# Attention on one core: weights, fixed rows and the first block of queries and keys made beside the preceding feed forward stage

## What was changed

The feed forward stage gets a partner, `beside`, called in every step. Attention's weights are loaded once the feed forward weights are split and are split themselves in steps 12 to 14; the fixed rows are made in step 13 and put into the stacks at once; q0 and k0 of chunk 0 are projected after steps 15 and 16, and their rows are made in steps 16 and 17 and go to memory and back. Behind the feed forward stage the first unit's scores come first, then q1 and k1, the second unit's scores, and the values. On GpSimd the clearing of v goes behind the bias additions, and buffers get new places: the probabilities and v where the feed forward weights were, the raw attention weights in that stage's raw buffer. `project` and the two row functions become methods and stay as they were.

```diff
--- before.py
+++ after.py
@@ Glu.tensor
             self.down(e, j)
+            if self.beside:
+                self.beside.beside_pe(e, j)
@@ Glu.scalar
+            if self.beside:
+                self.beside.beside_act(e, j)
+            elif self.hands and j == self.N - 2:
                 self.next.early_hi(e, 0)
-        if self.hands:
+        if self.hands and not self.beside:
             self.next.early_hi(e, 1)
-        elif not self.lends:
+        elif not (self.hands or self.lends):
             self.tail.final(self.tail.act, e, self.next and self.next.lead_act)
...
@@ Attention.__init__
+        self.pt = new("pT", [P, 2, 3, CHUNK])
+        self.p0, self.p1 = new("p0", [P, 3, 4, P]), new("p1", [P, 3, 4, SEQ])
+        self.v = new("v", [P, 4, self.PAIRS, 3 * HD])
+        assert a.off <= k.arena + Glu.FFN_LOW
+        a.off = k.arena + Glu.FFN_LOW
         self.st = [new(f"stack{i}", [P, KB, 4, CHUNK], F32R) for i in range(2)]
-        self.pt = new("pT", [P, 2, 3, CHUNK])
-        self.stH = new("rows_hi", [P, 2, CHUNK], F32R)
-        assert a.off == k.arena + Glu.FFN_LOW
         W = KB * HID
         self.wH, self.wL = new("w_hi", [P, 4 * W], F32R), new("w_lo", [P, 4 * W], F32R)
-        at = a.off
-        self.raw = new("w_raw", [P, 4 * W])
-        self.fix = [new(n, [64, CHUNK], t) for n, t in (("fix", F32), ("fix_hi", F32R), ("fix_lo", F32R))]
-        end, a.off = a.off, at
-        self.p0, self.p1 = new("p0", [P, 3, 4, P]), new("p1", [P, 3, 4, SEQ])
-        a.off = max(a.off, end)
-        self.v = new("v", [P, 4, self.PAIRS, 3 * HD])
-        self.mraw, self.mask, self.one = new("mask_raw", [P, P]), new("mask", [P, P], F32R), new("ident_r", [P, P], F32R)
...
+        assert a.off <= Glu.early_at(k)
+        a.off = Glu.ffn_raw_at(k)
+        self.raw, self.mraw = new("w_raw", [P, 4 * W]), new("mask_raw", [P, P])
+        assert a.off <= k.nc.sbuf_usable_end
+        own = Arena(k, tag)
+        own.off = k.gate_at
+        new = own.new
+        self.mask, self.one = new("mask", [P, P], F32R), new("ident_r", [P, P], F32R)
...
         acc = Arena(k, tag)
         acc.off = k.acc_at
+        self.fix = [acc.new(n, [64, CHUNK], t) for n, t in (("fix", F32), ("fix_hi", F32R), ("fix_lo", F32R))]
+        acc.off = k.acc_at
         self.oH, self.oL = acc.new("o_hi", [P, KB, CHUNK], F32R), acc.new("o_lo", [P, KB, CHUNK], F32R)
-        self.stL = acc.new("rows_lo", [P, 2, CHUNK], F32R)
+        self.stH, self.stL = acc.new("rows_hi", [P, 2, CHUNK], F32R), acc.new("rows_lo", [P, 2, CHUNK], F32R)
@@ Attention.sync
         self.prev.prev.freed(e)
+        e.wait_ge(self.prev.s_wH.sem, self.prev.s_wH.at(FFN_TILES))
+        e.wait_ge(self.prev.s_wL.sem, self.prev.s_wL.at(FFN_TILES))
         self.load(e)
         e.wait_ge(self.s_fix.sem, self.s_fix.at(2))
         for i in range(2):
             e.dma_start(self.fixed[i], self.fix[1 + i][:].bitcast(F32)).then_inc(self.s_kept.sem, 16)
         e.wait_ge(self.s_kept.sem, self.s_kept.at(32))
-        self.prev.freed(e)
@@ Attention.pool
         e.wait_ge(self.s_load.sem, self.s_load.at(16 * self.LOADS))
-        e.memset(self.v[:], 0.0).then_inc(self.s_one.sem, 1)
         for c in range(NCH - 1):
             bias(c)
+        self.prev.freed(e)
+        e.memset(self.v[:], 0.0).then_inc(self.s_one.sem, 1)
         divide(0)
@@ Attention
+    def project(self, e, name, c, bank):
+        k, which, kb = self.k, "qk".index(name[0]), int(name[1])
+        cols = slice(c * CHUNK, (c + 1) * CHUNK)
+        self.before.ready(e, c)
+        for b in range(KB):
+            wH, wL = (w[:, kb * P:(kb + 1) * P] for w in self.weight(which, b))
+            m = three(e, k.psum[:, bank, :], wH, wL, k.xH[:, b, cols], k.xL[:, b, cols], b == 0, b == KB - 1)
+        m.then_inc(self.s_in.sem, 1)
+
+    def beside_pe(self, e, j):
+
+        if j == 15:
+            e.wait_ge(self.s_wl.sem, self.s_wl.at(1))
+            self.project(e, "q0", 0, 4)
+        if j == 16:
+            self.project(e, "k0", 0, 7)
+        if j == 18:
+            e.wait_ge(self.s_lo.sem, self.s_lo.at(2))
@@ Attention.tensor
-        e.wait_ge(self.s_wl.sem, self.s_wl.at(1))
-        self.before.ready(e, NCH - 2)
+        e.wait_ge(self.s_fill.sem, self.s_fill.at(16 * 6 * KB))
+        scores(0)
+        self.project(e, "q1", 0, 3)
+        self.project(e, "k1", 0, 4)
+        scores(1)
         self.prev.taken(e, NCH - 1)
-        for i, name in enumerate(("q0", "k0", "q1", "k1")):
-            project(name, 0, i)
-        for p in range(2):
-            values(0, p, 4 + p)
-        e.wait_ge(self.s_fill.sem, self.s_fill.at(16 * 6 * KB))
-        e.wait_ge(self.s_lo.sem, self.s_lo.at(3))
-        scores(0)
-        scores(1)
+        values(0, 0, 5)
+        values(0, 1, self.BANK)
         for n in range(self.N):
             c, u = divmod(n, self.UNITS)
             if n + 2 < self.N:
                 scores(n + 2)
             job(c, u, 0)
+            if n == 0:
+                e.wait_ge(self.s_lo.sem, self.s_lo.at(4))
+                e.wait_ge(self.s_v.sem, self.s_v.at(1))
             turn(n)
@@ Attention
+    def beside_act(self, e, j):
+        if j == 12:
+            e.wait_ge(self.s_load.sem, self.s_load.at(16 * self.LOADS))
+            e.activation(self.wH[:, 0:W], self.raw[:, 0:W], ACT.Copy, scale=HD ** -0.5)
+        if j == 13:
+            e.activation(self.wH[:, W:], self.raw[:, W:], ACT.Copy).then_inc(self.s_wh.sem, 1)
+        if j == 16:
+            self.rows_hi(e, "q0", 0, 4)
+        if j == 17:
+            self.rows_hi(e, "k0", 0, 7)
+    def beside_dve(self, e, j):
+        if j == 13:
+            e.wait_ge(self.s_load.sem, self.s_load.at(16 * self.LOADS))
+            e.tensor_scalar(self.bqs[:], self.bq[:], HD ** -0.5, None, ALU.mult)
+            e.tensor_copy(self.mask[:], self.mraw[:])
+            e.tensor_copy(self.one[:], self.k.ident[:])
+            e.tensor_copy(self.fix[1][:], self.fix[0][:]).then_inc(self.s_fix.sem, 1)
+            e.wait_ge(self.s_fix.sem, self.s_fix.at(1))
+            e.tensor_tensor(self.fix[2][:], self.fix[0][:], self.fix[1][:].bitcast(F32),
+                            ALU.subtract).then_inc(self.s_fix.sem, 1)
+        if j == 14:
+            e.wait_ge(self.s_wh.sem, self.s_wh.at(1))
+            e.scalar_tensor_tensor(self.wL[:, 0:W], self.raw[:, 0:W], HD ** -0.5, self.wH[:, 0:W].bitcast(F32),
+                                   ALU.mult, ALU.subtract)
+            e.tensor_tensor(self.wL[:, W:], self.raw[:, W:], self.wH[:, W:].bitcast(F32),
+                            ALU.subtract).then_inc(self.s_wl.sem, 1)
+        if j == 16:
+            self.rows_lo(e, "q0", 0, 4)
+        if j == 17:
+            self.rows_lo(e, "k0", 0, 7)
@@ Attention.scalar
-            exps(n, 0)
-            exps(n, 1)
+        exps(0, 0)
+        exps(0, 1)
+        self.rows_hi(e, "q1", 0, 3)
+        self.rows_hi(e, "k1", 0, 4)
+        exps(1, 0)
+        exps(1, 1)
+        values_out(0, 0, 5)
+        values_out(0, 1, self.BANK)
         for n in range(self.N):
@@ Attention.vector
-        self.prev.freed(e)
-        for i, name in enumerate(("q0", "k0", "q1", "k1")):
-            rows_lo(name, 0, i)
-        for n in range(2):
-            first(n)
-            second(n)
+        first(0)
+        second(0)
+        self.rows_lo(e, "q1", 0, 3)
+        self.rows_lo(e, "k1", 0, 4)
+        first(1)
+        second(1)
         recip(0)
@@ program
-                parts[-2].hands = True
+                parts[-2].hands, parts[-2].beside = True, parts[-1]
```

More of the change, by code:

```diff
@@ L85, in __init__ @@
         self.accT = self.keep("accT", [P, KB, TOK])
+        self.gate_at = self.base
         self.gate = self.keep("gates", [NEXP, TOK])
@@ L508, in __init__ @@
     def __init__(self, k, tag, sizes, pack, gates, before, tail, handed=False):
-        self.prev = self.next = self.opening = None
+        self.prev = self.next = self.opening = self.beside = None
         self.handed, self.hands, self.guest, self.lends = handed, False, False, False
@@ L784, in scalar @@
                 tail.act(e, c, self.ACT_SLOTS[t])
-            if self.hands and j == self.N - 2:
+            if self.beside:
+                self.beside.beside_act(e, j)
+            elif self.hands and j == self.N - 2:
                 self.next.early_hi(e, 0)
-        if self.hands:
+        if self.hands and not self.beside:
             self.next.early_hi(e, 1)
-        elif not self.lends:
+        elif not (self.hands or self.lends):
             self.tail.final(self.tail.act, e, self.next and self.next.lead_act)
@@ L853, in vector @@
                 tail.choose(e, tc, tail.bank())
-            if self.hands and j == self.N - 2:
+            if self.beside:
+                self.beside.beside_dve(e, j)
+            elif self.hands and j == self.N - 2:
                 self.next.early_lo(e, 0)
         self.take(e, NCH * self.NG - 1)
-        if self.hands:
```

(47 more changed lines are left out.)

## The computation

```python
# stage 4, with n = layer norm of x (the transforms are folded into the weights beforehand)
x = x + 0.5 * ((silu(n @ Wg) * (n @ Wu)) @ Wd)          # 256 -> 1024 -> 256
# stage 5, with n = layer norm of the new x, 16 heads of 16 features
q, k, v = (split_heads(n @ W + b) for W, b in ((Wq, bq), (Wk, bk), (Wv, bv)))
attn = q @ k.T / sqrt(16) - slopes * (255 - arange(256))
attn = where(causal, attn, -huge)
x = x + merge_heads(softmax(attn) @ v) @ Wo + bo
```

## Baseline

| | |
|---|---|
| time, median of 3 | 2008.93 us (2002.93 to 2014.77) |
| profiled execution | 2008.52 us, its span 2006.6 us |
| TensorE matmul (PE) busy | 1839.1 us, 92% of the span |
| VectorE (DVE) busy | 1371.1 us, 68% |
| ScalarE (ACT) busy | 936.4 us, 47% |
| GpSimd (POOL) busy | 577.5 us, 29% |
| DMA | 146.39 MB, mean 73 GB/s |

### One profiled run, no edit

The page is one execution under the profiler, slowest core; times in us unless marked ns, Lnnn a source line. Parts: engine busy times, 40 slices in busy tenths (PEclk is TensorE's granted clock), DMA queues, the critical chain, the costliest instruction groups (busy, mean ns, idle before and its releaser), DMA issues.

```text
span 2006.6 us, 26187 instructions
## 1 busy us (share of the span) xinstructions
PE 1839.1 (92%) x9417; PEld 1398.8 (70%) x9417; DVE 1371.1 (68%) x1867; ACT 936.4 (47%) x1776; POOL 577.5 (29%) x383
## 2 busy tenths in 40 slices
PE   7999899999796997998769999999999969998898
PEld 5888688887343543544337888888888856776787
DVE  6666756577899999899986556566674545665533
ACT  3432323333776675776424333233343327887322
POOL 1000604000577776786730000000000114554000
PEclk9999999999898998999899999999999987999899
DMA  4332253210221221123202223131130035552100
GB/s 187 87 94 65 83 154 114 64 62 18 69 74 59 63 69 53 63 67 99 72 24 87 67 86 101 64 103 63 64 102 1 1 85 102 113 111 52 41 13 22
DMA packets 84186, 146.39 MB, mean 73 GB/s; under 512 B 13848, under 2 KB 23704, under 8 KB 83544
## 3 DMA queue, kind: packets, MB, share of 16 engines
q1 hardware_dynamic: 84056, 144.72, 25.1%
HBM read 130.38 MB, written 14.29 MB: 72 GB/s over the span
## 4 chain that ended last, share of the span: by engine, by line
PE 72%; DVE 14%; issue 6%; ACT 5%; DMA 1%; SPq 1%; POOL 0%; DVEq 0%; ACTq 0%; POOLq 0%
PE psum L160 19%; PE psum L161 18%; PE psum L162 18%; DVE scan_state L1545 5%; PE psum L1379 5%; PE psum L1273 2%; PE psum L1908 2%; PE psum L1300 1%; DVE scan_state L1552 1%; PE psum L1359 1%; PE psum L1887 1%; DVE moe_hidden_lo L844 1%; ACT psum L1479 1%; ACT attn_p L2040 1%; PE psum L1925 1%
## 5 line engine op out<-in xcount | busy, mean ns | idle before, releaser
L1156 POOL TENSOR_TENSOR scan_state<-scan_delta_u,scan_B_rows 128x1024 f32<-128x1024 f32 x127 | 299.6, 2368 | 143.1 <-PE psum L1379 127.0
L160 PE MATMUL psum<-xnT_hi,moe_w_hi 128*128 128x512 f32 x800 | 318.2, 398 | 6.9 <-DVE xnT_lo L463 5.0
L161 PE MATMUL psum<-xnT_lo,moe_w_hi 128*128 128x512 f32 x800 | 315.8, 395 | 0.0
L162 PE MATMUL psum<-xnT_hi,moe_w_lo 128*128 128x512 f32 x800 | 313.4, 392 | 0.0
L773 ACT ACTIVATE moe_hidden<-psum 128x512 f32<-128x512 f32 x200 | 119.5, 598 | 374.7 <-PE psum L162 374.7
L1545 DVE TENSOR_TENSOR_SCAN scan_state<-psum,scan_state 128x1024 f32<-128x1024 f32 x128 | 292.2, 2283 | 2.3 <-ACT psum L1479 2.0
L821 DVE TENSOR_TENSOR moe_gated_up<-moe_gate_rows,psum 128x512 f32<-128x512 f32 x184 | 126.6, 688 | 211.7 <-PE psum L162 127.7
L1379 PE MATMUL psum<-scan_state,ident 128*128 128x512 f32 x512 | 255.9, 624 | 0.0
L160 PE MATMUL psum<-moe_w_hi,moe_hidden_hi 128*128 128x256 f32 x800 | 230.8, 288 | 18.3 <-DVE moe_hidden_lo L844 17.4
L411 POOL TENSOR_SCALAR rstd<-mean_var 128x2 f32<-128x2 f32 x48 | 10.6, 220 | 774.6 <-DVE mean_var L445 774.1
L162 PE MATMUL psum<-moe_w_hi,moe_hidden_lo 128*128 128x256 f32 x800 | 226.9, 284 | 0.0
(11 more groups left out here) (226 smaller groups left out, 3530.6 us busy)
## 6 DMA issues: line engine op xcount, KB each, us to landing
scan_B_rows<-scan_B SPq DMA_DIRECT2D x127, 256.0 KB, 3.1
moe_gate_rows<-gate_table SPq DMA_DIRECT2D x176, 128.0 KB, 3.0
moe_w_raw<-moe_pack SPq DMA_DIRECT2D x50, 384.0 KB, 3.9
attn_stack<-attn_rows SPq DMA_DIRECT2D x96, 128.0 KB, 5.6
moe_gate_rows<-gate_table SPq DMA_DIRECT2D x32, 224.0 KB, 3.1
ffn_w_raw<-ffn_pack SPq DMA_DIRECT2D x16, 384.0 KB, 3.8
moe_gate_rows<-gate_table SPq DMA_DIRECT2D x32, 160.0 KB, 2.6
moe_gate_rows<-gate_table SPq DMA_DIRECT2D x24, 192.0 KB, 2.9
```

The source lines that it names most:

```text
L160: e.matmul(out, wH, xH, start=start, stop=False)
L161: e.matmul(out, wH, xL, start=False, stop=False)
L162: return e.matmul(out, wL, xH, start=False, stop=stop)
L1156: e.tensor_tensor(self.st[q % self.NBUF][:], self.dtu[:, 2 * h:2 * h + 2, :], self.Bs[:, q % self.RING, :].unsqueeze(1).broadcast_to([P, 2 ...
```

## On the chip

New time over old: 0.9871, so faster.

The kernel after took 1984.94 us (median) against 2007.91 us before, a ratio of 0.9871 with a 95% interval of 0.9846 to 0.9897. Timed a second time, beside other kernels, it took 1986.4 us against 2006.53 us, 0.9898 (0.9882 to 0.9915). The 1984.94 us is the median of four executions, one of which ran in a slow state (3224.29 us at a mean granted clock of 0.72); the ratio leaves it out, and the median of the other three is 1982.73 us. By the two ratios the change saves 20 to 26 us, 1.0 to 1.3%.

A forecast was written before the change was run, and what follows sets the result against it. The prediction took TensorE to set the pace except in the handover, where the first scores wait for the stack transfer. It summed 21 - 4 - 2 + 8, about 23 to 24 us off 2008.93, to 1985 us, range 1977 to 1995.

The forecast's parts named there:

- First scores some 21 us earlier: Handover to attention: with the stack round trip made during the feed forward stage, first scores start near 1631 us, some 21 us earlier.
- The last step's wait: Last feed forward step: the vector engine's weight splits leave it, taking about 1.4 of its 2.83 us wait.
- About 4 us given back by the second block and the values: Among the first scores: second projections (2.8 us) and values (1.4 us) now stand there, costing about 4 us.
- 1 to 3 us of wait for the second round trip: Fifth unit of scores: it may wait 1 to 3 us for the second block's stack, a trip of about 14 us.
- 6 to 9 us from the clock, since the long gap is gone: Behind the handover: without the long idle gap TensorE mostly keeps its clock, saving 6 to 9 us, later rows included.
- The sum: Whole kernel: 21 - 4 - 2 + 8, about 23 to 24 us saved from 2008.93 us.
- the first term: Handover: the 21 us by which the first scores should start earlier.
- The other side: Six feed forward steps: added splits and row evictions cost 2.8 us waits, 17 us in all, clock falls anyway, about 2006 us.

## Review

### Why the prediction was right

The kernel is 20 to 26 us faster (1984.94 us against 2007.91 us, then 1986.4 us against 2006.53 us) because the first block of queries and keys makes its way through memory during the feed forward stage, so that the first scores, which had waited 10.25 us for that transfer, follow the last down product at once; and because the second block and the values fill TensorE's gaps among the first scores. Between fixed points of the traces, from the first down product of the feed forward stage to the last weighting of values, the kernel went from 361.3 to 335.3 us, and the experiments split these 26.0 us into steps: with only weights and fixed rows made early it is 3.8 us less (5.5 in a second trace), with the first block beside the stage too another 13.4, and with the second block and the values behind the first scores another 8.8. The parts of the forecast, one by one:

- **First scores some 21 us earlier.** Right: 22.7 us. The last step's wait fell from 2.83 to 1.37 us, as forecast at 1.4 less, and the last down product started 136.9 us behind the first one where it had started at 136.8, although 2.8 us of projections had come in between. The part not forecast is another 1.1 us: the feed forward step beside GpSimd's bias additions waited 1.7 us instead of 2.8. In the trace GpSimd's clearing of v no longer stands before these additions, and they stretch one VectorE operation less. A kernel with all four projections put back behind the stage waited 11.05 us for the stacks again and took 2001.33 us.
- **About 4 us given back by the second block and the values.** The work was counted too low and its cost too high. The forecast put the values at 1.4 us; they are 24 matmuls 0.12 us apart, 2.9 us, so that 5.7 us of TensorE work moved. From the first score to the first transposes took 14.2 us with this work in between, and 12.2 us in a kernel that had it ahead of the first scores: 2.0 us given back, as TensorE would have stood waiting for exponentials for most of the rest. (The kernel before took 13.9 us there, but at half clock.) Ahead of the first scores the same work put them off by 7.2 us, with the wait for the sums that came with it, and that kernel took 1990.48 us.
- **1 to 3 us of wait for the second round trip.** It all but stayed out, by a narrow margin. The last low keys of that block ended at 1636.81 us, the last load of the stack was complete at 1651.02 us, 14.2 us later as forecast, and the fifth unit's scores started at 1651.11 us after 0.40 us of idle time. The profile names no releaser for it; by the times it was this load. In the second trace of the same kernel the load was complete 0.44 us before these scores, and nothing waited.
- **6 to 9 us from the clock, since the long gap is gone.** Somewhat too large, and in good part for the wrong reason. In the 24 us behind the first score the granted clock did rise from 0.50 to 0.93. But with the gap of the kernel before filled by matmuls it rose to 0.64 only, the stretch from the first score to the last weighting of values shrank by 2.4 us, and the time did not change (ratio 0.9999, interval 0.9982 to 1.0016). With the second block ahead of the scores, and no gap, it was 0.64 too. The first three units of scores are so thin that TensorE loses its clock on them: it was busy 5.67 of 8 us around the fall, with waits of at most 1.5 us. Thirty matmuls without use put among them in that kernel brought the clock to 1.00 and the stretch from 198.3 to 194.4 us. What keeps most of the clock in the changed kernel is therefore work standing among the first scores, here q1, k1 and the values. From half clock (200.0 us in the kernel before) to full clock (194.4) the stretch is 5.6 us shorter, by the traces alone: two traces of one kernel differ by 1.1 us in it, and the times (0.9918 without and 0.9919 with the thirty matmuls) do not resolve a difference.
- **The sum.** Forecast were 21 for the first score and, behind it, -4 - 2 + 8 = 2; measured were 22.7 and 3.3. If the thirty matmuls cost nothing themselves, the 3.3 are 5.6 us of clock less 2.3 us for the added work and a wait together. So costs counted some 4 us too high stood against a clock counted 2 us too high, and that the part behind the first score came out near is partly luck. The range and the direction rest on the first term, which was right by its mechanism.
- **The other side**, 17 us of new waits in the feed forward stage, did not happen: TensorE was busy 70.47 of 70.50 us and 42.00 of 42.00 us where the added work ran. The added splits and row evictions fitted into the slack of six steps there. (Its price of about 2006 us was also low: 21 - 4 - 2 - 17 leaves no gain, so about 2011 us.)

The Trainium skill, "TensorE: Matmul & The Clock Gate", section "A second HAM failure mode: psum-queue depth-cycling", describes a kernel whose short idle times between groups of matmuls are enough to make the clock fall. By that section the fall without a long gap was to be expected. The trace with 0.64 and waits of at most 1.5 us agrees.

Open is why the whole kernel differs by several microseconds ahead of the feed forward stage from one execution to the next, and how the 20.5 us of the second timing and the 26.0 us of the traces go together beyond that scatter. The effect of GpSimd's clearing was seen in the traces and not tried by itself. No run had the first scores at full clock with nothing at all among them, so the price of the moved work (2.0 us) is read from a kernel whose clock fell on the way, and may be somewhat higher.

### What to carry to other kernels

Where two stages meet, look for the first item of the next one that makes a round trip through memory, and start it while the stage before still has slack on the engines that evict and split; TensorE pays only its matmuls, here 2.8 us. Check when the next item's own round trip ends: here the second one ended just in time. Work that must follow anyway is best put among the first dependent items (scores, maxima, exponentials), where TensorE would wait: here 5.7 us of it cost about 2 us there and kept most of the clock, while ahead of them the same work cost its full time and a wait, 7.2 us. Count such work from its matmuls in the trace, the values too. When a forecast counts a better clock, ask how busy the stretch itself keeps TensorE, not only how long the gap before it was.

### What the runs showed of the hardware

The granted clock fell from 1.00 to 0.50 at 1640.7 us, in a stretch of three dependent units of scores, and stayed there for 17 us; TensorE had no idle time longer than 1.38 us in the 10 us ahead of the fall, and none longer than 1.51 us before full clock came back. TensorE's timeline of the kernel with the second block ahead shows the same instructions at either clock; four matmuls of the scores take 0.66 and then 1.11 us, twelve transposes 2.76 us where they take 1.47 at full clock:

```profile
1638.49 0.66 PE L1899 MATMUL psum<-attn_stack,attn_stack 50*128 50x128 f32 x4 [1.38 <-ACT attn_p L2070]
...
1642.00 1.11 PE L1899 MATMUL psum<-attn_stack,attn_stack 50*128 50x128 f32 x4
...
1645.35 1.22 PE L1907 MATMUL psum<-attn_stack,attn_stack 50*128 50x256 f32 x4 [1.51 <-ACT attn_p L2076]
...
1647.09 2.76 PE L1928 MATMUL psum<-ident,attn_p 128*128 128x128 f32 x12
...
1661.62 1.47 PE L1928 MATMUL psum<-ident,attn_p 128*128 128x128 f32 x12
```

GpSimd's additions over 128x1024 floats stretch a VectorE operation that runs beside them. In the kernel after, two normalizing operations of a chunk take 4.41 us there, where such a pair took 0.73 us at 1600.19 us in the kernel before, with GpSimd idle:

```profile
1604.82 4.79 POOL L1788 TENSOR_TENSOR X<-X,attn_bo 128x1024 f32<-128x1024 f32 x2
```

```profile
1605.34 4.41 DVE L454 TENSOR_SCALAR x_stage<-X,mean_var,rstd 128x256 f32<-128x256 f32 x2
```

The Trainium skill, "SBUF — State Buffer", section "Who interferes with whom", says that VectorE and GpSimd share a pair of ports, which some VectorE instructions need, `tensor_scalar` in its two-port modes among them, and which one instruction holds to its end while the other waits. These lines agree, 4.41 us against 4.79 us. A down product waited 1.71 us for what followed, so this is the next thing to move.
